# Blanking the record slots of a sparse-graph and mixture-of-experts layer by copies in main memory early on, in place of clearing the unused ones in the last block

## The chip, the cores and the metric

The kernel runs on one core of a Trainium2 chip. A core has a matrix engine (TensorE, PE in the rows), a vector engine (VectorE, DVE), a scalar engine (ScalarE, ACT), a general engine (GpSimd, POOL) and a sync engine (SyncE, SP), and 16 DMA engines between main memory (HBM) and the on-chip memory (SBUF). DMAs are issued from SP, ACT or POOL and wait in a queue for each issuer. Times are microseconds (us) of the device; less is better.

## The reference, cut to what matters

```python
# x: (10000, 128), adj: (10000, 10000), 8 experts, 128 -> 512 -> 128
b = layernorm(x) @ W_user.T + b_user
x = x + relu(adj @ (item_feat @ W_item.T + b_item) + b)          # the graph part
t = layernorm(x)
probs = softmax(t @ gate_w + gate_b); idx = argmax(probs); prb = probs[idx]
pos = (cumsum(one_hot(idx), axis=0) * one_hot(idx)).sum(-1) - 1   # place of a token at its expert
kept = pos < C                                                    # C = ceil(1.25 * 10000 / 8) = 1563
buf[idx, pos] = t                                                 # (8, C, 128), zero where no token came
y = relu(buf @ w1 + b1) @ w2 + b2
x = x + nan_to_num(y[idx, pos] * prb * kept)
```

The graph part reads the 400 MB of `adj` once. The second part sends each token to one expert.

## The kernel before

**The graph part.** The 10,000 users are worked off in 20 blocks of 500 (`BLOCKS`, `BLOCK`). A block is 20 groups of four 128-row chunks of the transposed `adj` (the last group is shorter). For each group SP loads 1 MB into a ring of ten buffers, `raw` (L414), as soon as PE is done with the group that stood there ten groups before (`lo_used`). ACT casts it to `a_hi` (L545, a ring of four), DVE subtracts the cast from the original, `a_lo` (L746), and PE multiplies: two products with `a_hi` (L1210, L1212) and, one group later, one with `a_lo` (L1221). A float32 product is so made of three passes. Each engine's program is written out by hand: the numbers `g == ...` in each `body` say after which group a side task stands. Four blocks are written out ahead (`PEEL`), then a loop of two blocks a turn, then two blocks written out.

**The side tasks of a block.** A block behind, PE turns the finished users (`turn_x1`, L1256), ACT takes them to `rec` (`take_x1`, L563), DVE and POOL form mean and 1/sqrt (`x1_variance`, `x1_scale` L1103, `x1_offset`), DVE chooses the expert (`choose`, `pick`), PE counts (`count`, `total`, L1269), and DVE works out each token's slot (`assign`, `settle`). Two blocks behind, POOL writes the tokens' records (128 values, gate, 1/sqrt, offset, token number: 528 bytes) to their slots in main memory, `rec_d`, by four indirect DMAs (`scatter`, L1111), and writes tokens past the capacity straight to `out` (`pass_on`, L1117).

**The slots.** `rec_d` has 8 x `SLOTS_E` rows. The second part reads it in whole units of up to 496 slots, so a slot to which no token came must hold a blank record: zeros and a token number beyond all tokens, whose result is then dropped. Before, this is done in the last block, once the counts of the first 17 blocks are known: DVE finds which runs of 14 slots no token has begun (`find_unused`) and where the started run's empty slots are (`find_edges`); POOL fills a zero tile (`set_zeros`, L1124, L1126), writes it over the unused runs by eight indirect DMAs (`clear_slots`, L1142) and over the edges by one (`clear_edges`, L1134), waits for all of them, and only then scatters the last three blocks.

**The second part.** The experts are worked off by falling count. Of the first expert two units are loaded within the last block. The order of the others, and with it all further loads, needs the total over all tokens: `find_rest` on DVE, which waits for PE's `total` (L1269) of the last block, and sets `order_ready` for SP (L490). SP then loads weights (`load_w1` L451, `load_w2` L457) and records (`load_rec` L472). POOL writes the results (L1178).

Of the kernel before, what the change touches and what calls it, by code (L numbers as in the profile page):

```python
# [18 lines left out]
TP = 125  # L19
# [36 lines left out]
RUN = 14  # L56
RUNS = 120
SLOTS_E = RUNS * RUN
assert SLOTS_E >= max(UNIT_END)
SLOTS = EXPERTS * SLOTS_E  # L60
EDGE = EXPERTS * RUN
assert max(RUNS, EDGE) <= TP
# [19 lines left out]
for _name, _n in (("ident", HID), ("gate_w", EXPERTS), ("w_user", HID), ("tri", TP), ("rev", TILES * EXPERTS), ("tok", 2 * TILES),  # L82
                  ("gate_b", TILES * EXPERTS),
                  ("run_at", 1), ("run_no", EXPERTS), ("edge_of", EXPERTS),
                  ("starts", RUNS), ("edge_no", 1), ("edge_at", 1), ("b_user", 1),
                  ("unit_end", UNITS_E)):
    COLS[_name] = (_at, _at + _n)
    _at += _n
# [3 lines left out]
def build(nc, adj_m, adj_r, items_t, x, x_t, consts, item_consts, w1, w2, rec_d, out):  # L92
    ctx = ExitStack()
    with ctx:  # L94
# [13 lines left out]
        def const(name, rows=128):  # L108
# [14 lines left out]
        zeros = h_raw[:, 0:RUN * REC]  # L123
# [47 lines left out]
        used = sb("used", [RUNS, EXPERTS])  # L171
        clear_runs = sb("clear_runs", [RUNS, EXPERTS], U32)
        cut_of = sb("cut_of", [EDGE, EXPERTS])
        begun = h_raw[0:EDGE, RUN * REC:RUN * REC + RUNS]
        edge, runs_begun, edge_no, edge_slot, taken = (sb(name, [EDGE, 1]) for name in
                                                       ("edge", "runs_begun", "edge_no", "edge_slot", "taken"))
        clear_edge = sb("clear_edge", [EDGE, 1], U32)
# [38 lines left out]
        order_rest = clear_runs[0:1, :]  # L216
        lead = used[0:1, :]
# [18 lines left out]
        zeros_set = sem("zeros_set")  # L236
        total_done = sem("total_done")
        clear_runs_ready = sem("clear_runs_ready")
        clear_edge_ready = sem("clear_edge_ready")
        runs_cleared = sem("runs_cleared")  # L240
        edges_cleared = sem("edges_cleared")
# [42 lines left out]
        dve_unused_chain = sem("dve_unused_chain")  # L284
# [229 lines left out]
        def _(act):  # L514
# [11 lines left out]

            def h_high(g):
# [178 lines left out]
        def _(dve):  # L706
# [4 lines left out]
            unused_chain = Chain(dve, dve_unused_chain, 9)  # L711
# [116 lines left out]
            def find_unused():  # L828

                dve.wait_ge(total_done, 1)  # L830
                unused_chain.round(0)
                unused_chain.link(v.tensor_scalar(cut[:, :], ps_total, float(CAP), None, ALU.min))
                unused_chain.did(v.tensor_scalar(used[:, :], cut[0:RUNS, :], const("run_at", RUNS), BEYOND,
                                                 ALU.is_gt, ALU.mult))
                unused_chain.link(v.tensor_tensor(cut_of[:, :], cut[0:EDGE, :], const("edge_of", EDGE), ALU.mult))
                unused_chain.link(v.tensor_reduce(edge[:, :], cut_of[:, :], AX.X, ALU.add))
                v.tensor_tensor(clear_runs[:, :], used[:, :], const("run_no", RUNS),
                                ALU.add).then_inc(clear_runs_ready, 1)

            def find_edges():  # L840

                dve.wait_ge(hi_used, (BLOCKS - 1) * GROUPS + 4)
                unused_chain.link(v.tensor_scalar(begun[:, :], const("starts", EDGE), edge[:, :], None, ALU.is_lt))
                unused_chain.link(v.tensor_reduce(runs_begun[:, :], begun[:, :], AX.X, ALU.add))
                unused_chain.did(v.tensor_scalar(edge_no[:, :], runs_begun[:, :], float(RUN), const("edge_no", EDGE),
                                                 ALU.mult, ALU.add))
                unused_chain.link(v.tensor_scalar(edge_slot[:, :], runs_begun[:, :], float(RUN),
                                                  const("edge_at", EDGE), ALU.mult, ALU.add))
                unused_chain.link(v.tensor_tensor(taken[:, :], edge[:, :], edge_no[:, :], ALU.is_gt))
                v.scalar_tensor_tensor(out=clear_edge[:, :], in0=taken[:, :], scalar=BEYOND,  # L850
                                       in1=edge_slot[:, :], op0=ALU.mult, op1=ALU.add).then_inc(clear_edge_ready, 1)
# [42 lines left out]
            def find_rest():  # L894
# [8 lines left out]
                dve.wait_ge(runs_cleared, EXPERTS * 16)  # L903
                dve.wait_ge(edges_cleared, 16)
# [41 lines left out]
            def body(i, q):  # L946
                b = i * 2 + q
                fixed = isinstance(b, int)
                for g in range(GROUPS):
# [35 lines left out]
                    if g == 12 and fixed and b == BLOCKS - 2:  # L985
                        find_unused()
# [105 lines left out]
        def _(pool):  # L1092
# [28 lines left out]
            def set_zeros():  # L1121

                pool.wait_ge(hi_used, (BLOCKS - 1) * GROUPS + 4)
                p.memset(zeros[0:TP, :], 0.0).then_inc(zeros_set, 1)  # L1124
                pool.wait_ge(zeros_set, 1)
# [325 lines left out]
```

## Time and profile before

| | |
|---|---|
| median of 3 runs | 1350.68 us (1349.1 to 1350.9) |
| the profiled execution | 1349.38 us, of which its span is 1347.6 us |
| busy: PE, DVE, ACT, POOL | 97%, 88%, 70%, 40% of the span |
| moved | 441.52 MB, mean 328 GB/s |
| granted TensorE clock | 0.99 of full speed |

Busy shares are averages over a long stretch of 20 blocks and a tail of some 200 us; matmuls are pipelined and their ends modelled, so PE counts as busy also where it only keeps pace. In the rows below, L-numbers are lines of the kernel before, "<-" names what released an instruction, "issue" is time in which nothing in the profile was waited for, and SPq is SP's own sequencer.

### The profile page before, as it was taken

The page shows a single profiled execution, that of the slowest core. Times are in us where ns is not written, and L with a number is a line of the kernel's source. Part 1 is how long each engine was busy: PE and PEld are TensorE (multiplying, and loading weights), DVE is VectorE, ACT ScalarE, POOL GpSimd, SP SyncE. Part 2 cuts the span into 40 slices and gives each one's busy share as a digit, 9 for nine tenths or more (in the row PEclk, how much of TensorE's full clock was granted, in tenths as well). Part 3 has the DMA queues.
Part 4 walks back from the last instruction along what each step waited for, and adds up shares of the span by engine and source line. Part 5 has one row for each costly group of instructions (what it writes and reads, how often), then busy time and mean ns, then how long its engine had stood idle before and what let it go on. Part 6 is the DMA issues. An engine that isn't in the chain of part 4 may idle for free. (4 is left out here: it accounts for less than half of the span.)

```text
span 1347.6 us, 19376 instructions
## 1 busy us (share of the span) xinstructions
PE 1308.6 (97%) x6026; PEld 1077.9 (80%) x6026; DVE 1179.6 (88%) x1828; ACT 941.7 (70%) x918; POOL 533.2 (40%) x332
## 2 busy tenths in 40 slices
PE   7999999999999999999999999999999999799993
PEld 6888888888888888888888888888888888577772
DVE  7999989898898998989989899898898988577774
ACT  4777767767677676776767768767677676587771
POOL 0001063250431514415134052350532636777887
PEclk9999999999999999999999999999999999899997
DMA  8999999999999999999999999999999995343310
GB/s 322 358 379 407 413 399 398 375 378 386 366 381 370 374 392 367 381 377 371 386 366 376 380 375 374 378 373 385 370 378 379 368 369 226 102 113 91 78 46 4
DMA packets 96743, 441.52 MB, mean 328 GB/s; under 512 B 26601, under 2 KB 34551, under 8 KB 96695
## 3 DMA queue, kind: packets, MB, share of 16 engines
q1 hardware_dynamic: 68815, 417.83, 81.3%
q0 software_dynamic: 21920, 12.86, 3.8%
q10 hardware_dynamic: 5960, 10.24, 2.3%
q8 instruction: 24, 0.39, 0.1%
q14 instruction: 24, 0.20, 0.0%
HBM read 427.77 MB, written 23.83 MB: 335 GB/s over the span
## 5 line engine op out<-in xcount | busy, mean ns | idle before, releaser
L746 DVE TENSOR_TENSOR a_lo<-raw,a_hi 128x2000 fp32r<-128x2000 f32 (+1 forms) x400 | 864.0, 2187 | 76.3 <-ACT a_hi L545 74.4
L545 ACT CAST a_hi<-raw 128x2000 fp32r<-128x2000 f32 (+1 forms) x400 | 724.0, 1827 | 272.6 <-PE bank L1212 170.9
L1210 PE MATMUL bank<-a_hi,h_hi 128*128 128x500 f32 x1560 | 613.3, 393 | 0.7 <-issue 0.7
L1212 PE MATMUL bank<-a_hi,h_lo 128*128 128x500 f32 x1560 | 606.0, 388 | 0.0
L1221 PE MATMUL bank<-a_lo,h_hi 128*128 128x500 f32 x1560 | 418.1, 389 | 0.0
L1210 PEld LDWEIGHTS bank<-a_hi,h_hi 128*128 128x128 f32 x1560 | 293.5, 188 | 59.1 <-issue 1.3
L1221 PEld LDWEIGHTS bank<-a_lo,h_hi 128*128 128x128 f32 x1560 | 293.2, 188 | 58.9
L1212 PEld LDWEIGHTS bank<-a_hi,h_lo 128*128 128x128 f32 x1560 | 294.0, 188 | 56.7
L1103 POOL TENSOR_TENSOR late<-ve,neghalf 125x4 f32<-125x4 f32 x20 | 55.3, 2765 | 620.1 <-DVE ve L763 620.1
L1178 POOL DMA_INDIRECT out<-raw x101 | 138.8, 1374 | 42.0 <-issue 31.3
L1117 POOL DMA_INDIRECT out<-late,kept_out x76 | 134.7, 1772 | 23.1 <-issue 23.1
L1111 POOL DMA_INDIRECT records<-late,slot x80 | 134.2, 1678 | 22.9 <-issue 22.9
L1328 PE MATMUL bank<-raw 128*128 128x372 f32 (+5 forms) x248 | 90.3, 507 | 0.9 <-ACT raw L663 0.9
L1328 PEld LDWEIGHTS bank<-raw 128*128 128x128 f32 x248 | 45.7, 194 | 28.9 <-issue 15.4
L1099 POOL TENSOR_TENSOR xrs<-xve,neghalf 125x4 f32<-125x4 f32 x20 | 28.9, 1446 | 93.6 <-DVE xve L763 93.2
L655 ACT ACTIVATE raw<-bank,raw 128x372 f32<-128x372 f32 (+5 forms) x124 | 63.6, 592 | 1.6 <-PE bank L1319 1.3
L636 ACT ACTIVATE raw<-raw 124x128 f32<-124x128 f32 (+4 forms) x101 | 42.2, 492 | 7.0 <-DMA raw<-records 7.0
L663 ACT ACTIVATE raw<-bank,raw 128x372 f32<-128x372 f32 (+5 forms) x31 | 18.3, 592 | 39.2 <-PE bank L1328 37.0
L1317 PE MATMUL bank<-h_lo 128*128 128x372 f32 (+5 forms) x124 | 45.6, 368 | 0.0
L1318 PE MATMUL bank<-h_lo 128*128 128x372 f32 (+5 forms) x124 | 42.7, 344 | 0.0
L1319 PE MATMUL bank<-h_lo 128*128 128x372 f32 (+5 forms) x124 | 42.5, 343 | 0.0
L1041 DVE TENSOR_TENSOR raw<-bank,raw 124x384 f32<-124x384 f32 (+5 forms) x31 | 18.3, 591 | 22.9 <-PE bank L1339 22.6
(147 smaller groups left out, 830.3 us busy)
## 6 DMA issues: line engine op xcount, KB each, us to landing
raw<-adj_m SPq DMA_DIRECT2D x380, 1000.0 KB
raw<-adj_m SPq DMA_DIRECT2D x20, 500.0 KB
xT<-x_t ACTq DMA_DIRECT2D x20, 250.0 KB
late<-items_t SPq DMA_DIRECT2D x19, 256.0 KB, 4.9
xb<-x ACTq DMA_DIRECT2D x20, 224.0 KB
raw<-records SPq DMA_DIRECT2D x14, 191.8 KB
raw<-w SPq DMA_DIRECT2D x8, 258.5 KB
raw<-w SPq DMA_DIRECT2D x8, 256.0 KB
```

The costliest lines, as they stand in the source:

```text
L545: last = nc.scalar.copy(a_hi[:, g % HI_RING, 0:m], raw[:, g % RAW, 0:m])
L655: nc.scalar.activation(hm[:, n % HM_RING, f, 0:m], ps_mid[f][:, 0:m], ACT.Relu, bias=bias_of(n, f)).then_inc(hm_ready, 1)
L746: last = v.tensor_tensor(a_lo[:, g % RAW, 0:m], raw[:, g % RAW, 0:m], a_hi[:, g % HI_RING, 0:m].bitcast(F32), ALU.subtract)
L1103: p.tensor_tensor(rec[:, q, :, C_RSTD:C_RSTD + 1], ve[:, :].unsqueeze(2), neghalf[:, :].unsqueeze(2), ALU.pow).then_inc(rstd_ready, 1)
L1111: p.indirect_dma_start(rec_d, bass.IndirectOffsetOnAxis(ap=slot[:, q, j:j + 1], axis=0), rec[:, q, j, :], None, bounds_check=SLOTS - 1, oo ...
L1117: p.indirect_dma_start(out, bass.IndirectOffsetOnAxis(ap=kept_out[:, q, j:j + 1], axis=0), rec[:, q, j, 0:HID], None, bounds_check=USERS - ...
L1178: p.indirect_dma_start(out, bass.IndirectOffsetOnAxis(ap=tokq[0:slot_rows(n), n % YRING, j:j + 1].bitcast(U32), axis=0), yout[0:slot_rows( ...
L1210: nc.tensor.matmul(acc[q][:, 0:BLOCK], h_hi[:, k * HID:(k + 1) * HID], a, start=(k == 0), stop=False)
L1212: last = nc.tensor.matmul(acc[q][:, 0:BLOCK], h_lo[:, k * HID:(k + 1) * HID], a, start=False, stop=False)
L1221: last = nc.tensor.matmul(acc[q][:, 0:BLOCK], h_hi[:, k * HID:(k + 1) * HID], a_lo[:, g % RAW, c * BLOCK:(c + 1) * BLOCK], start=False, st ...
L1317: nc.tensor.matmul(to, w1_hi[:, w, cols], x2q_hi[:, n % 2, 0:m], start=True, stop=False)
L1328: last = nc.tensor.matmul(ps_y[:, 0:m], wb2[:, w, f * HID:(f + 1) * HID], hm[:, n % HM_RING, f, 0:m], start=(f == 0), stop=(f == FC - 1))
```

## The change

Each slot of every expert is made blank before a token comes to it. A new input `blank` (8 x 198 records, 836 KB) holds blank records. `lay_blank(k)`, issued by ACT, copies it within main memory to slots 198 k to 198 k + 197 of each of the eight experts; there are eight such copies, 6.7 MB in all, three in the second block (`b == 1`), three in the third and two in the fourth. POOL waits for three copies before it scatters block 0 (`blanked[0]`), for three more before block 1, and for the last two before it goes on to the loop. `SLOTS_E` goes from 1680 to 1584.

The clearing goes: `set_zeros`, `clear_slots`, `clear_edges`, `find_edges`, four of the five steps of `find_unused` (now `find_kept`), their waits and 139 columns of constants. In the last block POOL now scatters and passes on in the order of all other blocks.

```diff
-RUN = 14
-RUNS = 120
-SLOTS_E = RUNS * RUN
+BLANKS = 8
+BLANK = -(-max(UNIT_END) // (2 * BLANKS)) * 2
+SLOTS_E = BLANKS * BLANK
+BLANK_AT = {(1, 1): 0, (1, 7): 1, (1, 13): 2, (2, 2): 3, (2, 9): 4, (2, 16): 5, (3, 2): 6, (3, 9): 7}
...
+            def lay_blank(k, done):
+
+                slots = rec_d.rearrange("(e r) c -> e r c", e=EXPERTS)[:, k * BLANK:(k + 1) * BLANK, :]
+                act.dma_start(slots.rearrange("e (h r) c -> e h (r c)", h=2),
+                              blank.rearrange("e (h r) c -> e h (r c)", h=2)).then_inc(done, 16)
...
                 for g in range(GROUPS):
                     high(b, g)
+                    if fixed and (b, g) in BLANK_AT:
+                        lay_blank(BLANK_AT[b, g], blanked[b - 1])
...
             def find_rest():
...
                 dve.wait_ge(total_done, 2)
-                dve.wait_ge(runs_cleared, EXPERTS * 16)
-                dve.wait_ge(edges_cleared, 16)
...
                         if g == 6:
                             x1_variance(b - 1, 0)
-                            find_edges()
...
             def body(i, q):
                 b = i * 2 + q
                 fixed = isinstance(b, int)
                 if not fixed or b > 0:
                     x1_scale(b - 1, 1 - q)
-                if is_last(b):
-                    set_zeros()
-                    clear_slots()
-                    clear_edges()
-                    pool.wait_ge(slots_ready, b - 1)
-                    pass_on(q)
-                    pool.wait_ge(edges_cleared, 16)
-                    pool.wait_ge(runs_cleared, EXPERTS * 16)
+                if fixed and 1 < b < PEEL:
+                    pool.wait_ge(blanked[b - 2], 3 * 16)
                 if not fixed or b > 1:
                     scatter(b - 2, q)
-                if not fixed or 1 < b < BLOCKS - 1:
                     pass_on(q)
+                if fixed and b == PEEL - 1:
+                    pool.wait_ge(blanked[2], 2 * 16)
                 if not fixed or b < BLOCKS - 1:
                     x_scale(b + 1)
...
             scatter(BLOCKS - 2, 0)
+            pass_on(0)
             x1_scale(BLOCKS - 1, 1)
-            pass_on(0)
             scatter(BLOCKS - 1, 1)
```

On ACT, in the second block, these rows stood between the casts of its groups 1 to 9 before:

```order
L545 CAST a_hi<-raw 128x2000 [waits lo_ready,hi_used,raw_loaded1]
L545 CAST a_hi<-raw 128x2000 [waits lo_ready,hi_used,raw_loaded2]
...
L545 CAST a_hi<-raw 128x2000 [waits lo_ready,hi_used,raw_loaded7]
L545 CAST a_hi<-raw 128x2000 [waits lo_ready,hi_used,raw_loaded8]
L521 DMA xb<-x 112x512 [waits xl_ready]
L521 DMA xb<-x 13x512
```

And these stand there now (line numbers of the changed kernel; 8x2x13068 is the shape of the copy, experts by halves by values):

```order
L537 CAST a_hi<-raw 128x2000 [waits lo_ready,hi_used,raw_loaded1]
L516 DMA records<-blank 8x2x13068
L537 CAST a_hi<-raw 128x2000 [waits lo_ready,hi_used,raw_loaded2]
...
L537 CAST a_hi<-raw 128x2000 [waits lo_ready,hi_used,raw_loaded7]
L516 DMA records<-blank 8x2x13068
L537 CAST a_hi<-raw 128x2000 [waits lo_ready,hi_used,raw_loaded8]
L507 DMA xb<-x 112x512 [waits xl_ready]
L507 DMA xb<-x 13x512
```

Nothing is taken away there; a copy without a wait of its own is put in behind a cast, and the third of the block stands in the same way behind group 13.

On POOL, from the start of the last block to the end of the scatters, before:

```order
L1103 TENSOR_TENSOR late<-ve,neghalf 125x4 [waits var_ready]
L1124 MEMSET h_raw 125x1848 [waits hi_used]
L1126 MEMSET h_raw 125x14 [waits zeros_set]
L1142 DMA records<-h_raw,clear_runs 960x1848 [waits clear_runs_ready,zeros_set]
L1142 DMA records<-h_raw,clear_runs 960x1848 x7
L1134 DMA records<-h_raw,clear_edge 13440x132 [waits clear_edge_ready]
L1117 DMA out<-late,kept_out 10000x128 [waits slots_ready]
L1117 DMA out<-late,kept_out 10000x128 x3
L390 TENSOR_TENSOR carrier_pool<-one 125x1 [waits slots_ready,runs_cleared,edges_cleared]
L1111 DMA records<-late,slot 13440x132 x4
L390 TENSOR_TENSOR carrier_pool<-one 125x1 [waits slots_ready]
L1103 TENSOR_TENSOR late<-ve,neghalf 125x4 [waits var_ready]
```

And now:

```order
L1075 TENSOR_TENSOR late<-ve,neghalf 125x4 [waits var_ready]
L376 TENSOR_TENSOR carrier_pool<-one 125x1 [waits slots_ready]
L1083 DMA records<-late,slot 12672x132 x4
L1089 DMA out<-late,kept_out 10000x128 x4
L376 TENSOR_TENSOR carrier_pool<-one 125x1 [waits slots_ready]
L1083 DMA records<-late,slot 12672x132 x4
L1089 DMA out<-late,kept_out 10000x128 x4
L1075 TENSOR_TENSOR late<-ve,neghalf 125x4 [waits var_ready]
```

Two memsets, nine indirect DMAs and the wait for their landing are gone ahead of the last `x1_scale` (the last row of each); the two scatters stand earlier, and the last `pass_on(0)` has come ahead of that `x1_scale`.

## Rows read from the trace of the kernel before

**Rows 1.** The page: span, and the DMA engines' busy tenths in 40 slices

```profile
span 1347.6 us, 19376 instructions
...
DMA  8999999999999999999999999999999995343310
```

**Rows 2.** Waits of PE: engine, line, waited for, us in total, times, longest

```profile
PE bank L1269 <- DVE run L826: 2.7, 1, 2.7
```

**Rows 3.** Timeline of PE, one side task in two blocks: start, us, what

```profile
101.56 1.09 PE L1256 MATMUL bank<-cst,gnn 128*125 128x136 f32 x8
156.99 1.09 PE L1256 MATMUL bank<-cst,gnn 128*125 128x136 f32 x8
```

**Rows 4.** Waits of ACT between 120 and 150 us

```profile
ACT a_hi L545 <- DMA raw<-adj_m: 5.5, 8, 1.0
```

**Rows 5.** Stretches of 57 us: engines' busy time, PEclk, DMA share, GB/s

```profile
114.00:171.00 57.00, 57.00 (x260) 47.57 (x259) 54.25 (x74) 43.69 (x33) 9.21 (x4) 1.00 1.01 413
171.00:228.00 57.00, 57.00 (x260) 47.56 (x260) 52.23 (x74) 40.95 (x31) 22.44 (x13) 1.00 1.02 401
228.00:285.00 57.00, 57.00 (x260) 47.57 (x260) 52.17 (x72) 40.39 (x32) 22.24 (x13) 1.00 1.00 381
285.00:342.00 57.00, 57.00 (x260) 47.56 (x260) 52.10 (x74) 41.19 (x31) 21.11 (x12) 1.00 0.99 377
```

**Rows 6.** Timeline, second block's group 11: its cast and PE's first product

```profile
112.04 1.88 ACT L545 CAST a_hi<-raw 128x2000 fp32r<-128x2000 f32 x1 [1.01 <-DMA raw<-adj_m]
...
116.50 0.38 PE L1210 MATMUL bank<-a_hi,h_hi 128*128 128x500 f32 x1
```

**Rows 7.** Timeline, last block's group 0: load issued, PE's first product

```profile
1061.97 0.34 SPq L414 DMA_DIRECT2D raw<-adj_m  x1
...
1083.27 0.39 PE L1210 MATMUL bank<-a_hi,h_hi 128*128 128x500 f32 x1
```

**Rows 8.** DMA issues of the page: KB each, us from issue to landing

```profile
cst<-consts SPq DMA_DIRECT2D x1, 302.5 KB, 4.2
```

**Rows 9.** Half-microsecond stretches in the tail, record loads pending; columns as in rows 5

```profile
1172.00:1172.50 0.50, 0.50 (x2) 0.29 (x1) 0.03 (x1) 0.00 (x0) 0.20 (x2) 0.50 0.43 94
...
1175.00:1175.50 0.50, 0.00 (x0) 0.00 (x0) 0.00 (x0) 0.50 (x2) 0.29 (x1) 1.00 0.42 147
```

**Rows 10.** Timeline of POOL in the last block

```profile
1103.60 1.06 POOL L1142 DMA_INDIRECT records<-h_raw,clear_runs  x1 [0.88 <-POOL h_raw L1126]
...
1122.52 3.09 POOL L1117 DMA_INDIRECT out<-late,kept_out  x1 [0.30 <-issue]
...
1138.54 0.19 POOL L390 TENSOR_TENSOR carrier_pool<-one 125x1 f32<-125x1 f32 x1 [6.48 <-DMA records<-h_raw,clear_edge]
...
1151.20 1.06 POOL L1103 TENSOR_TENSOR late<-ve,neghalf 125x4 f32<-125x4 f32 x1
```

**Rows 11.** Timeline of the other engines in and behind the last block

```profile
1106.95 0.16 DVE L943 SCALAR_TENSOR_TENSOR slot<-drop,slotf 125x4 uint32<-125x4 f32 x1
...
1147.02 0.65 ACT L563 COPY late<-bank 125x256 f32<-125x256 f32 x2 [2.71 <-DMA records<-late,slot]
...
1149.02 0.17 DVE L763 TENSOR_SCALAR ve<-mv 125x4 f32<-125x4 f32 x1
1149.93 0.68 ACT L663 ACTIVATE raw<-bank,raw 128x496 f32<-128x496 f32 x1 [0.40 <-issue]
...
1151.76 0.47 PE L1328 MATMUL bank<-raw 128*128 128x372 f32 x1
...
1154.90 0.27 PE L1269 MATMUL bank<-run,one_r 125*125 125x8 f32 x1 [2.67 <-DVE run L826]
```

**Rows 12.** The page's groups: line, op, count, busy us, mean ns, idle before

```profile
L1117 POOL DMA_INDIRECT out<-late,kept_out x76 | 134.7, 1772 | 23.1 <-issue 23.1
```

**Rows 13.** The chain that ended last, pieces of it: start, us, what

```profile
1160.26 0.46 SPq L491
...
1169.87 4.84 DMA raw<-records
```

More of the change, by code:

```diff
@@ L55 @@
 assert all(UNIT_END[RANK_AT[r + 1] - 1] >= MOST[r] for r in range(EXPERTS)) and UNIT <= 512
-RUN = 14
-RUNS = 120
-SLOTS_E = RUNS * RUN
-assert SLOTS_E >= max(UNIT_END)
+BLANKS = 8
+BLANK = -(-max(UNIT_END) // (2 * BLANKS)) * 2
+SLOTS_E = BLANKS * BLANK
 SLOTS = EXPERTS * SLOTS_E
-EDGE = EXPERTS * RUN
-assert max(RUNS, EDGE) <= TP
+BLANK_AT = {(1, 1): 0, (1, 7): 1, (1, 13): 2, (2, 2): 3, (2, 9): 4, (2, 16): 5, (3, 2): 6, (3, 9): 7}
+assert 3 * BLANK >= BLOCK and 6 * BLANK >= 2 * BLOCK and BLANKS * BLANK >= 3 * BLOCK
 BODY = 8
@@ L83 @@
                   ("gate_b", TILES * EXPERTS),
-                  ("run_at", 1), ("run_no", EXPERTS), ("edge_of", EXPERTS),
-                  ("starts", RUNS), ("edge_no", 1), ("edge_at", 1), ("b_user", 1),
+                  ("b_user", 1),
                   ("unit_end", UNITS_E)):
@@ L89, with build @@
 NCONST = _at
[L92 removed]
+def build(nc, adj_m, adj_r, items_t, x, x_t, consts, item_consts, w1, w2, blank, rec_d, out):
     ctx = ExitStack()
@@ L170, in build @@
         cut = sb("cut", [TP, EXPERTS])
[L171 to L177, printed above, removed]
         base = sb("base", [TP, TILES])
@@ L215, in build @@
         order = sb("order", [1, 1], U32)
-        order_rest = clear_runs[0:1, :]
-        lead = used[0:1, :]
+        order_rest = sb("order_rest", [1, EXPERTS], U32)[:, :]
+        lead = sb("lead", [1, EXPERTS])
         landed_at = sb("landed_at", [1, BODY], U32)
@@ L235, in build @@
         consts_loaded = sem("consts_loaded")
-        zeros_set = sem("zeros_set")
         total_done = sem("total_done")
[L238 to L241, printed above, removed]
+        blanked = [sem(f"blanked{i}") for i in range(3)]
         scattered = [sem(f"scattered{i}") for i in range(2)]
@@ L283, in build @@
         dve_chain = sem("dve_chain")
-        dve_unused_chain = sem("dve_unused_chain")
+        dve_kept_chain = sem("dve_kept_chain")
         x_chain_done = sem("x_chain_done")
@@ L826, in pick, with find_kept @@
                 v.tensor_tensor(run[:, 3, :], run[:, 2, :].bitcast(F32), oh[:, 3, :], ALU.add).then_inc(run_ready, 1)
-            def find_unused():
+            def find_kept():
                 dve.wait_ge(total_done, 1)
[L831 to L851, printed above, removed]
+                kept_chain.round(0)
+                kept_chain.link(v.tensor_scalar(cut[:, :], ps_total, float(CAP), None, ALU.min))
             number = rev[0:1, 0, :]
@@ L985, in body @@
                     if g == 12 and fixed and b == BLOCKS - 2:
-                        find_unused()
+                        find_kept()
                     if g == 13 and (not fixed or 0 < b < BLOCKS - 1):
@@ L1416 @@
     e = np.arange(EXPERTS)
-    put("run_at", (np.arange(RUNS) * RUN).astype(np.float32)[:, None])
-    put("run_no", (e[None, :] * (SLOTS_E // RUN) + np.arange(RUNS)[:, None]).astype(np.float32))
-    r = np.arange(EDGE)
-    put("edge_of", (r[:, None] // RUN == e[None, :]).astype(np.float32))
-    put("starts", np.tile((np.arange(RUNS) * RUN).astype(np.float32), (EDGE, 1)))
-    put("edge_no", (r % RUN - RUN).astype(np.float32)[:, None])
-    put("edge_at", (r // RUN * SLOTS_E + r % RUN - RUN).astype(np.float32)[:, None])
     put("unit_end", np.minimum(UNIT_END[:UNITS_E], CAP)[None, :].astype(np.float32))
     put("b_user", np.asarray(L0_gnn_b_user).reshape(HID, 1))
+    blank = np.zeros((EXPERTS, BLANK, REC), np.float32)
+    blank.view(np.uint32)[:, :, C_TOK] = NO_TOKEN
     arrays = {
@@ L1441 @@
             np.asarray(L0_ffn_b2).reshape(EXPERTS, HID, 1)], axis=2),
+        "blank": blank,
     }
```

22 lines of the change are left out of this document (1 added, 21 removed).

## The prediction

> **What bounds the kernel now.** I read the page first: the span is 1347.6 us, and the DMA engines are busy at nine tenths for 33 of 40 slices, the graph part, and far less in the tail [rows 1]. So two things may bound the first 1,140 us: PE or the stream of `adj`. The timeline of PE settles it. The same side task comes 55.43 us after itself, from the second block on [rows 3], and the waits of PE show nothing in the graph part: what the clearing can touch is one wait of 2.7 us in the tail, for the counts of the last block [rows 2]. PE sets the pace.
>
> The DMA engines are close behind, however. Until 150 us ACT still waits for loads [rows 4], and in the 57 us from 114 us on the engines are full (share 1.01) at 413 GB/s; then 401, 381, and from 285 us on 377, which is what PE consumes [rows 5]. So the stream starts late, catches up at its own limit of 413 GB/s, and has its ten buffers full only at some 250 us. The second to fourth block, where the copies go, are the stretch in which it has not yet caught up. That is the fact on which the forecast rests.
>
> How much slack the stream has there: in the second block, the cast of group 11 waited for its load, ran from 112.04 to 113.92 us, and PE took the group at 116.50: 2.6 us [rows 6]. From then on slack grows by what the engines move beyond 377 GB/s [rows 5]: (413 - 377) x 57 = 2.05 MB by 171 us, worth 5.0 us at 413 GB/s; (401 - 377) x 57 = 1.37 MB, worth 3.3 us, by 228 us; 0.5 us more by 285 us. That makes 7.6 us at 171, about 9.1 at 196 and 10.9 at 228, 11.4 in the end. The other way round, a load of the last block was issued at 1061.97, and PE took its group at 1083.27, 21.3 us later [rows 7]. Of these 1.9 are the cast [rows 6], and a load takes 2.5 us for its 1.02 MB and some 3.5 us beside it (4.2 us for 302.5 KB less 0.7 for its bytes [rows 8]): 13.4 us are left. I take 12 us of slack behind the fourth block.
>
> **The change, part by part.**
>
> *The copies.* There are eight of 836,352 bytes (8 experts x 198 slots x 528 bytes), read and written in main memory. No row of before shows a DMA with both ends there, so I bound it. From below: they cost nothing if the engines had room beside the loads; but they are at a share of 1.01 in this very stretch, so this is only the edge. If they spread over all 16 engines as the loads of `adj` do, a copy takes 836,352 / 413 GB/s = 2.03 us of all engines. What speaks against that is the shape, 8 x 2 x 13068, with 8 outermost, not 128 rows. The nearest rows for a shape that does not fall into 16 equal parts are the record loads of 124 rows: with three of them on their way, the engines' share is 0.42 to 0.43 at 94 to 147 GB/s [rows 9]. So the split follows the outer count, and I take eight engines. One engine moves 413 / 16 / 1.01 = 25.6 GB/s, its 104,544 bytes take 4.09 us, and as each load of `adj` needs all 16 engines, the stream falls back by 4.1 us a copy. From above: if an engine needs as long again to write to main memory as to read from it, 8.2 us a copy.
>
> The Trainium skill, "DMA: Bandwidth & Descriptors", section "Why a DMA increments its semaphore by 16 and not by 1", has a rule for this: a DMA from SP or ACT runs on the largest number of engines up to 16 that divides the outermost dimensions of both sides. By it, 124 rows use 4 engines, which the trace agrees with (share well under one half), and the copy uses 8. By all 16 the sum below would come to +2 us, by the rule to +18.
>
> *What they cost PE.* The eight copies take 8 x 4.09 = 32.7 us from the stream, and 12 us of that are slack: PE stalls 20.7 us in all. It builds up by copies: behind the third (some 119 us) 12.3 less 3.2 = 9 us, behind the sixth (179 us) 24.5 less 8.1 = 16 us, then 21. Each stall of PE gives slack back once only, so they don't add beyond this; from the fifth block on the stream catches up unnoticed. A stall pushes everything behind it. On ACT the issue itself is cheap and the casts wait anyway. The rows of `x` for the next block stand behind a copy in ACT's queue and are wanted nine groups later, 25 us.
>
> *POOL's waits for the copies.* `scatter` of block 0 comes in the third block, over 40 us behind the third copy, and so for the next. The last wait stands ahead of `x_scale(4)`, at the fourth block's end, some ten groups behind the last copy. I cost them at nothing; were they late, the scatter would be, and it has a block's time until `rec` is filled again.
>
> *The clearing.* POOL begins it at 1103.60, the late `pass_on` at 1122.52, and waits until 1138.54 for the clears to land; so the two scatters end at 1151.2, and only then does the last `x1_scale` run, at 1151.20 [rows 10]. Its input was there at 1149.19, and ACT's `take_x1` ahead of that had waited 2.71 us for a scatter to land, until 1147.02 [rows 11]. With the clearing gone, the scatter of block 17 can start when its slots are known, at 1107.1 us [rows 11], and 16 indirect DMAs at 2.07 us (1.77 and 0.30 of issue [rows 12]) end at 1140.3, ahead of the 1146.5 at which `x1_scale` is then wanted. `take_x1` starts 2.7 us sooner, `x1_scale` another 2.0, so the choice of experts is 4.7 us sooner ready.
>
> But PE is late next: `total` (1154.90, after a wait of 2.67 us) stands behind the second product of unit 1, which begins when ACT's `take_y` (1149.93 to 1150.61) is done and ends at 1152.23 [rows 11]. That does not move. So 1154.90 becomes 1152.25, a gain of 2.65 us. From there the chain runs through DVE, SP at 1160.26 and the record loads at 1169.87 [rows 13], with nothing of another origin in between, so the whole tail moves by 2.65 us.
>
> *The rest.* DVE loses ten small steps in its two last blocks, where PE does not wait for it: nothing. 71 KB less of constants at the start: 0.2 us.
>
> The sum: +20.7 - 2.65 - 0.2 = +17.9 us on the profiled execution's own 1349.4 us (span 1347.6 to 1365.5). It lies 1.3 us under the median of the runs; on the median, 1368.6. I say 1368.
>
> **The rivals.**
>
> *A byte copied within main memory costs its engine twice*, once for reading and once for writing. For it: the loads have one end in SBUF, and nothing here shows both ends on one memory. Against it: an engine at 25.6 GB/s reads and writes at once already. Then 8 x 8.2 = 65.4, less 12 of slack, is 53.4 us of stall, and with -2.85 the time is 1350.7 + 50.6 = 1401 us. The Trainium skill, same page, section "Latency and other measured facts", gives 214 GB/s for copies between HBM tensors; its measured load is about twice as fast. No run here shows that yet.
>
> *The copies spread over all 16 engines.* Then 8 x 2.03 = 16.3 us. The tight place is behind the seventh copy (196 us): 14.2 less 9.1 = 5.1 us of stall. 1350.7 + 5.1 - 2.85 = 1353 us, 0.17% more. Half-speed copies on 16 engines give the main forecast again.
>
> *The copies are hidden, and the kernel gets faster.* It decides if a copy takes less than some 1.1 us from the stream while three are laid in the second block, or 1.5 us over all eight. Then only the tail counts: 1350.7 - 2.85 = 1347.9 us, 0.21% less. For it speaks that PE has no stall there now and the ring is ten groups deep; against it the full engines at 413 GB/s.
>
> *The tail gains nothing*, as POOL is not done with its indirect DMAs by 1146.5: 2.65 us more in each case, which the ranges hold.
>
> **How the numbers follow.** The measurement can tell about 0.2%, 2.7 us, from no change. Eight engines at load speed, or 16 at half: 0.47, likeliest, 1368 us, own range 1361 to 1378 (slack 9 to 15 us, a local bunching of DVE's or ACT's work on top, copies up to a quarter slower than loads). Eight engines at half speed: 0.33, 1390 to 1404. All 16 at load speed: 0.11, mostly within 0.2%. Hidden: 0.07, half of it faster by over 0.2%. Something else, slower: 0.02. The first two hold 8 in 10, so the range goes from 1358 to 1404. Faster 0.05, same 0.11, slower 0.84.
>
> **What would show it.** The stretches of 57 us should show PE's distance between the same side task above 55.43 us in the second to fourth blocks, adding up to some 21 us, ACT waiting for loads of `adj` up to some 300 us, and 55.43 again later. GB/s in these stretches should fall under 400 although there is more to move, since eight engines do all the copying. In the tail, POOL's last `x1_scale` should follow its input at once, and the wait of PE at `total` be gone. The forecast is wrong if the copies come at 16 engines' speed, if a copy takes 8 us of the stream, or if the stream had room that the share of 1.01 hides.

## The result and the profile after

| | before | after |
|---|---|---|
| median of 4 runs each | 1349.89 us (1348.1 to 1350.9) | 1366.49 us (1365.51 to 1367.98) |
| the profiled execution, its span | 1349.38, 1347.6 us | 1365.51, 1363.7 us |
| TensorE clock granted over the span | 0.99 | 0.988 |

The ratio is 1.0128 (95% interval 1.0115 to 1.0140): the change costs 16.6 us. The forecast was 1368 us, made of +17.9 on a median of 1350.7 over three runs (a fourth has since brought that down to 1349.89); the span was to grow by 17.9, and grew by 16.1.

First the page of the changed kernel (its line numbers are used below: the copy is L516, the cast L537, PE's products L1151, L1153, L1162 and L1169, the side task `turn_x1` L1197, `total` L1210, `x1_scale` L1075). The rows with tenths have 40 slices; the last is the queue of ACT's DMAs: packets, MB, share of 16 engines.

```profile
span 1363.7 us, 19354 instructions
...
PEclk9989998999999999999999999999999999999997
DMA  8999999999999999999999999999999995243310
GB/s 335 344 360 409 405 371 361 374 393 392 381 394 381 383 379 374 390 363 381 374 372 386 370 374 380 369 379 376 373 389 366 379 373 199 75 111 97 79 45 4
...
q10 hardware_dynamic: 6152, 16.93, 3.6%
```

PE's granted clock has two dips that it did not have before, in the third and seventh slice (68 to 102 us, 205 to 239 us), and the GB/s of the sixth to eighth slice, 371, 361 and 374, lie under those of the fourth and fifth though there is more to move. The queue of ACT has 192 packets more than before (5960 then), 24 for each copy.

The same side task of PE in the second to fifth block and in the last one; its distance was 55.43 us and its first and last start 101.56 and 1143.44 us before [rows 3]:

```profile
107.37 1.09 PE L1197 MATMUL bank<-cst,gnn 128*125 128x136 f32 x8
...
166.83 1.09 PE L1197 MATMUL bank<-cst,gnn 128*125 128x136 f32 x8
...
230.38 1.09 PE L1197 MATMUL bank<-cst,gnn 128*125 128x136 f32 x8
...
287.72 1.09 PE L1197 MATMUL bank<-cst,gnn 128*125 128x136 f32 x8
...
1163.40 1.09 PE L1197 MATMUL bank<-cst,gnn 128*125 128x136 f32 x8
```

So PE is 5.8 us late at the first, the next distances are 59.46, 63.55 and 57.34 us, which adds 4.0, 8.1 and 1.9, and 20.0 us stay until the end of the graph part. The whole loss arises in the three blocks with copies.

How far PE had come before the first copy differs by up to 1.8 us from profile to profile of kernels that are alike up to there, and a lateness read off two profiles holds that difference too. It can be taken out. The first product of the second block, ahead of any effect of a copy, after and before:

```profile
84.79 0.39 PE L1151 MATMUL bank<-a_hi,h_hi 128*128 128x500 f32 x1
```

```profile
85.49 0.39 PE L1210 MATMUL bank<-a_hi,h_hi 128*128 128x500 f32 x1
```

PE was 0.7 us ahead here, so the copies cost it 20.7 us rather than 20.0. Below, a lateness "from PE's own start" is counted in this way, from this block's second group on, or from its first where a copy has already held up the second. From the second group to the last side task the kernel before takes 1055.48 us, and so do, to the hundredth, the two experiments in which no copy stalls PE.

The waits of PE (engine, line, waited for: us in total, times, longest), where the graph part had none before [rows 2]:

```profile
PE bank L1151 <- ACT a_hi L537: 9.9, 6, 3.0
...
PE bank L1169 <- DMA h_hi<-h_hi: 4.0, 1, 4.0
```

And who ACT waited for in the whole span, then between 360 and 420 us:

```profile
ACT a_hi L537 <- DMA raw<-adj_m: 99.1, 81, 5.8
```

```profile
ACT a_hi L537 <- DMA raw<-adj_m: 7.0, 8, 1.4
```

PE waits for casts, ACT for loads of `adj`: 99.1 us over the span against 28.9 before. The last of these waits lie between 360 and 420 us; so long the stream had not caught up.

The stretches of 57 us, columns as in [rows 5]:

```profile
57.00:114.00 57.00, 52.76 (x249) 43.80 (x248) 48.88 (x49) 37.72 (x32) 2.94 (x1) 0.94 0.95 363
114.00:171.00 57.00, 53.52 (x243) 44.08 (x242) 46.79 (x57) 38.21 (x30) 5.86 (x2) 1.00 1.00 406
171.00:228.00 57.00, 52.36 (x221) 42.47 (x220) 45.49 (x69) 33.52 (x24) 20.71 (x11) 0.94 0.95 364
228.00:285.00 57.00, 55.35 (x253) 45.88 (x251) 50.46 (x72) 40.32 (x31) 22.70 (x11) 1.00 0.99 382
285.00:342.00 57.00, 57.00 (x260) 47.59 (x260) 54.58 (x74) 44.67 (x37) 20.09 (x11) 1.00 1.01 389
```

From 114 us on PE's products fall from 260 a stretch to 243, 221 and 253, while the engines move 406, 364 and 382 GB/s where it was 413, 401 and 381 [rows 5]. More to move, and less moved: some engines stood idle while others copied, as the next rows show for the first copy.

What the first copy did, closer. `h_hi<-h_hi` is the second of two transfers of 8 KB within SBUF that pack the short last chunk, which PE multiplies in the second block for the first time. Start, us, engine, what, and in brackets the wait:

```profile
83.27 0.83 ACTq L516 DMA_DIRECT2D records<-blank  x1
...
83.57 0.58 SPq L416 DMA_DIRECT2D h_hi<-h_hi  x1
...
91.22 0.79 PE L1169 MATMUL bank<-a_hi,h_hi 128*128 128x500 f32 x1 [4.01 <-DMA h_hi<-h_hi]
...
91.81 0.62 PE L1151 MATMUL bank<-a_hi,h_hi 128*128 128x500 f32 x1
...
93.36 1.86 ACT L537 CAST a_hi<-raw 128x2000 fp32r<-128x2000 f32 x1 [5.83 <-DMA raw<-adj_m]
```

And the stretch within PE's wait, columns as before:

```profile
88.00:90.00 2.00, 0.00 (x0) 0.00 (x0) 2.00 (x2) 0.00 (x0) 0.00 (x0) 0.84 0.48 196
```

PE did nothing for 4.0 us; in these 2 us of them the DMA engines were at a share of 0.48 and moved 196 GB/s: half of them worked. Before, the same 2 us had a share of 1.03 and 432 GB/s. The small transfer, issued 0.3 us behind the copy, landed after 7.6 us, where it had taken 2.2 before. Then PE's products take 0.62 us in place of 0.39: the granted clock is at its lower level, 1.2 GHz, for 6.8 us, from 89.4 to 96.2 us, and once more from 205.4 us on, around a wait of 3.02 us that ends at 206.42.

The tail. POOL's last `pass_on`, ACT's `take_x1`, the input of `x1_scale`, itself, and PE's `total`; they answer to [rows 10, 11]:

```profile
1160.62 1.19 POOL L1089 DMA_INDIRECT out<-late,kept_out  x1 [0.31 <-issue]
...
1164.53 0.65 ACT L555 COPY late<-bank 125x256 f32<-125x256 f32 x2 [0.25 <-PE bank L1197]
...
1166.53 0.17 DVE L757 TENSOR_SCALAR ve<-mv 125x4 f32<-125x4 f32 x1
...
1166.79 1.04 POOL L1075 TENSOR_TENSOR late<-ve,neghalf 125x4 f32<-125x4 f32 x1 [4.98 <-DVE ve L757]
...
1171.75 0.46 PE L1210 MATMUL bank<-run,one_r 125*125 125x8 f32 x1
```

POOL is done 5 us before its `x1_scale` is wanted, ACT's wait for a landing scatter is gone, and `total` has no wait. From the side task to `total` it took 11.46 us before (1143.44 to 1154.90) and takes 8.35 now: 3.1 us gained. To the end of the span it is 20.0 - 16.1 = 3.9 us. The other 0.8 us could be the clock's, but that is not shown. Before, PE's wait of 2.67 us was followed by this (its own trace, columns as before):

```profile
1156.00:1160.00 4.00, 4.00 (x15) 2.83 (x13) 3.54 (x24) 1.44 (x4) 3.32 (x4) 0.57 0.13 26
```

and the same place after shows a granted clock of 1.00:

```profile
1172.00:1176.00 4.00, 3.66 (x24) 2.81 (x23) 3.08 (x20) 2.46 (x6) 0.87 (x2) 1.00 0.02 4
```

Before, there was a second stretch of this kind at 1170 to 1174 us, together 6.8 us at the lower clock; after, there is none in the tail. Against the clock as the cause speaks that the two experiments below with one and with two copies, which keep the clearing, have 10.2 us of it in the tail, and take 204.0 and 203.9 us from the side task to the end of the span, no longer than the 204.2 of the kernel before.

### The profile page after: what moved, and what is told of

The parts are those of the page before. It is cut to its first block, busy times and chain, and to the rows that moved or that the text cites. A ratio compares the mean times of both kernels' runs of the same rounds, so it can differ in the third digit from the quotient of the medians.

```text
span 1363.7 us, 19354 instructions
## 1 busy us (share of the span) xinstructions
PE 1311.6 (96%) x6026; PEld 1077.7 (79%) x6026; DVE 1180.6 (87%) x1818; ACT 943.4 (69%) x918; POOL 527.4 (39%) x321
## 4 chain that ended last, share of the span: by engine, by line
PE 86%; DMA 8%; DVE 2%; issue 2%; ACT 1%; POOL 1%; SPq 1%; POOLq 0%; ACTq 0%
PE bank L1151 24%; PE bank L1162 24%; PE bank L1153 23%; DMA raw<-adj_m 6%; PE bank L1269 5%; PE bank L1258 2%; PE bank L1259 1%; PE bank L1260 1%; PE bank L1197 1%; PE bank L1134 1%; ACT a_hi L537 1%; DVE a_lo L740 1%; POOL out L1119 1%; PE bank L1246 1%; PE bank L1280 1%
## 5 line engine op out<-in xcount | busy, mean ns | idle before, releaser
L537 ACT CAST a_hi<-raw 128x2000 fp32r<-128x2000 f32 (+1 forms) x400 | 725.3, 1826 | 293.7 <-PE bank L1153 138.2
L1151 PE MATMUL bank<-a_hi,h_hi 128*128 128x500 f32 x1560 | 615.5, 395 | 10.3 <-ACT a_hi L537 9.9
L1153 PE MATMUL bank<-a_hi,h_lo 128*128 128x500 f32 x1560 | 607.5, 389 | 0.0
L1162 PE MATMUL bank<-a_lo,h_hi 128*128 128x500 f32 x1560 | 419.3, 389 | 0.0
L1151 PEld LDWEIGHTS bank<-a_hi,h_hi 128*128 128x128 f32 x1560 | 294.6, 189 | 71.4 <-ACT a_hi L537 12.3
L1162 PEld LDWEIGHTS bank<-a_lo,h_hi 128*128 128x128 f32 x1560 | 294.2, 189 | 59.4
L1153 PEld LDWEIGHTS bank<-a_hi,h_lo 128*128 128x128 f32 x1560 | 295.0, 189 | 56.8
L1075 POOL TENSOR_TENSOR late<-ve,neghalf 125x4 f32<-125x4 f32 x20 | 53.3, 2667 | 638.3 <-DVE ve L757 638.3
L1083 POOL DMA_INDIRECT records<-late,slot x80 | 142.7, 1784 | 22.9 <-issue 22.9
L1089 POOL DMA_INDIRECT out<-late,kept_out x76 | 138.9, 1828 | 23.2 <-issue 23.2
L657 ACT ACTIVATE raw<-bank,raw 128x372 f32<-128x372 f32 (+5 forms) x31 | 18.4, 592 | 40.6 <-PE bank L1269 40.6
```

Source lines behind the costliest of these rows:

```text
L537: last = nc.scalar.copy(a_hi[:, g % HI_RING, 0:m], raw[:, g % RAW, 0:m])
L1083: p.indirect_dma_start(rec_d, bass.IndirectOffsetOnAxis(ap=slot[:, q, j:j + 1], axis=0), rec[:, q, j, :], None, bounds_check=SLOTS - 1, oo ...
L1089: p.indirect_dma_start(out, bass.IndirectOffsetOnAxis(ap=kept_out[:, q, j:j + 1], axis=0), rec[:, q, j, 0:HID], None, bounds_check=USERS - ...
L1151: nc.tensor.matmul(acc[q][:, 0:BLOCK], h_hi[:, k * HID:(k + 1) * HID], a, start=(k == 0), stop=False)
L1153: last = nc.tensor.matmul(acc[q][:, 0:BLOCK], h_lo[:, k * HID:(k + 1) * HID], a, start=False, stop=False)
L1162: last = nc.tensor.matmul(acc[q][:, 0:BLOCK], h_hi[:, k * HID:(k + 1) * HID], a_lo[:, g % RAW, c * BLOCK:(c + 1) * BLOCK], start=False, st ...
```

## The experiments

Two theories stood against each other; both grant that it is the copies that cost. **A, bytes per engine against the stream's slack:** a copy occupies eight of 16 engines for 4 us, every load of `adj` needs all 16, and PE pays what the sum of the copies exceeds the slack by, wherever a copy stands. **B, a local harm:** what costs is where and in how long pieces the copies come: the small packing transfers behind the 52 KB pieces of the first copy, PE's wait of 4 us for them and the clock that falls after it are a loss that a better place or smaller pieces would avoid. What A says of the engines stands in the packet records of the changed kernel: a copy goes out as 16 pieces of 52,272 bytes, eight on their way at a time (for a moment nine in the first copy), and eight arrivals report its end (16 + 8 are the 24 packets above). The median piece takes 1.93 us, which is 27.1 GB/s an engine; those of the first copy took 2.2 to 3.0 us.

The experiments' medians are over 4 to 10 runs, with 13 runs of the kernel before beside the first four (median 1349.01) and 26 beside the last four (1349.6).

### The copies alone, clearing kept

```diff
+BLANK = 198
+BLANK_AT = {(1, 1): 0, (1, 7): 1, (1, 13): 2, (2, 2): 3, (2, 9): 4, (2, 16): 5, (3, 2): 6, (3, 9): 7}
...
+                    if fixed and (b, g) in BLANK_AT:
+                        lay_blank(BLANK_AT[b, g], blanked[b - 1])
...
+                if fixed and 1 < b < PEEL:
+                    pool.wait_ge(blanked[b - 2], 3 * 16)
```

(in the kernel before, with the last wait of the change too.)

> The kernel before with the eight copies put in and the clearing of the last block kept, so it pays for both and the copies' whole price is seen alone. Theory A (the copies stall PE in the second to fourth block by some 20 us, the missing clearing gives some 4 us back in the tail): about 20 us over the kernel before, 1370 us, PE's distance as in the changed kernel up to the tail, and the wait of 2.7 us at the count still there. Rival B (the copies cost 16 us and the tail gives nothing back): 1366 us, like the changed kernel.

Measured: 1367.1 us, ratio 1.0132 (1.0115 to 1.0149). Waits of PE, and the last block's side task:

```profile
PE bank L1224 <- ACT a_hi L553: 13.9, 9, 2.8
...
PE bank L1283 <- DVE run L836: 2.7, 1, 2.7
```

```profile
1161.49 1.09 PE L1270 MATMUL bank<-cst,gnn 128*125 128x136 f32 x8
```

All of the loss comes with the copies (PE 1161.49 - 1143.44 = 18.0 us late, 18.1 from its own start, span 1365.3), and the wait at `total` is back. The time alone would not part the two theories: against the 1349.01 us measured beside it, it is 18.1 us more, where A had 20 and B 16. The wait at `total` does, as B has the tail give nothing.

The first copy cost PE only 2.1 us here, and there was no wait for the packing transfer. That wait hangs on the order of two issues, which was the other one in this run:

```profile
84.27 0.58 SPq L433 DMA_DIRECT2D h_hi<-h_hi  x1
...
84.35 0.83 ACTq L532 DMA_DIRECT2D records<-blank  x1
```

The small transfer was issued 0.08 us ahead of the copy and landed after 2.8 us; in the changed kernel it came 0.3 us behind the copy and took 7.6. Nothing in the program orders the two, as they stand in different queues. In every profile with a copy at this place it goes the same way: PE waits long for the transfer where it was issued behind the copy, and 0.6 us or not at all where it was ahead. Why the eight copies together cost 2 to 3 us less than in the changed kernel stays open: the run with the first copy later, below, has nearly no such wait and is as late as the changed kernel.

### The same bytes over 16 engines

```diff
-BLANKS = 8
-BLANK = -(-max(UNIT_END) // (2 * BLANKS)) * 2
+BLANKS = 9
+BLANK = -(-max(UNIT_END) // (16 * BLANKS)) * 16
-BLANK_AT = {(1, 1): 0, (1, 7): 1, (1, 13): 2, (2, 2): 3, (2, 9): 4, (2, 16): 5, (3, 2): 6, (3, 9): 7}
+BLANK_AT = {(1, 1): 0, (1, 7): 1, (1, 13): 2, (2, 2): 3, (2, 9): 4, (2, 16): 5, (3, 2): 6, (3, 9): 7, (3, 16): 8}
-                act.dma_start(slots.rearrange("e (h r) c -> e h (r c)", h=2),
-                              blank.rearrange("e (h r) c -> e h (r c)", h=2)).then_inc(done, 16)
+                act.dma_start(slots.rearrange("e (h r) c -> h e (r c)", h=16),
+                              blank.rearrange("e (h r) c -> h e (r c)", h=16)).then_inc(done, 16)
```

> The changed kernel with nine copies of 176 slots an expert in place of eight of 198, the same bytes in all, with 16 outermost (16 x 8 x 1452), at the same places and a ninth behind the fourth block's group 16. Theory A (a transfer whose outermost count is 8 runs on eight engines, and the stream waits for these): all 16 engines share the copy, which takes 2 us of the stream instead of 4; of 16.3 us some 11 are slack; PE stalls 5 us, and with 4 us back in the tail it is level with the kernel before, 1348 to 1353 us. Rival B (the bytes matter, not the engines they run on, or the long pieces of 52 KB): 1366 us as the changed kernel. If the first copy's own stall, by the small transfers that pack the last chunk, stays whole: 4 us more, 1356 us.

(POOL's last wait is for three copies in place of two.)

Measured: 1350.13 us, ratio 1.0009 (0.9999 to 1.0019). PE's waits, the last side task, and the page's row on the copies (count, KB each, us to landing):

```profile
PE bank L1151 <- ACT a_hi L537: 1.4, 3, 0.7
```

```profile
1146.94 1.09 PE L1197 MATMUL bank<-cst,gnn 128*125 128x136 f32 x8
```

```profile
records<-blank ACTq DMA_DIRECT2D x9, 726.0 KB, 9.5
```

The same 6.7 MB, with 16 outermost in place of 8, cost 3.5 us (3.9 from PE's own start) in place of 20, against 5.1 worked out for this rival before. It is the strongest single test. Besides the number of engines it changes two things: there are nine copies, each 11% smaller, the last of them in a place of its own, and the pieces are shorter, 5,808 bytes for 52,272, which an experiment below takes alone. The Trainium skill, "DMA: Bandwidth & Descriptors", section "Why a DMA increments its semaphore by 16 and not by 1", states that the number of engines is the largest up to 16 that divides the outermost dimensions of both sides. The traces agree with it: eight arrivals a copy for 8 x 2 x 13068, 16 a copy for 16 x 8 x 1452.

### The first copy three groups later

```diff
-BLANK_AT = {(1, 1): 0, (1, 7): 1, (1, 13): 2, (2, 2): 3, (2, 9): 4, (2, 16): 5, (3, 2): 6, (3, 9): 7}
+BLANK_AT = {(1, 4): 0, (1, 7): 1, (1, 13): 2, (2, 2): 3, (2, 9): 4, (2, 16): 5, (3, 2): 6, (3, 9): 7}
```

> The changed kernel with the first copy behind the second block's group 4 in place of 1. Theory A (what counts is the sum of the copies against the stream's slack; a stall early on spares one later): the 4 us wait of PE for the 8 KB transfers goes, later stalls grow by as much, and the time stays within 2 us of the changed kernel, 1365 to 1367 us. Rival B (each stall adds, with the clock that falls behind it): 5 to 6 us less, 1361 us.

Measured: 1366.35 us, ratio 1.0121 (1.0098 to 1.0144).

```profile
PE bank L1169 <- DMA h_hi<-h_hi: 0.3, 1, 0.3
```

```profile
1163.35 1.09 PE L1197 MATMUL bank<-cst,gnn 128*125 128x136 f32 x8
```

The wait for the packing transfer is all but gone, 4.0 to 0.3 us, and PE is just as late at the end (1163.35 against 1163.40; from its own start 20.9 against 20.7): what the first copy does not take at 87 us, the others take later. B falls as far as the place is concerned. A stall there is not an extra, but the same debt called in early.

### Pieces of 4,752 bytes on the same eight engines

```diff
-                              blank.rearrange("e (h r) c -> e h (r c)", h=2)).then_inc(done, 16)
+                              blank.rearrange("e (h r) c -> e h (r c)", h=2),
+                              max_dma_last_dim=4752).then_inc(done, 16)
```

> The changed kernel with each copy cut into pieces of 4,752 bytes (8 x 22 x 1188), still 8 outermost. Theory A (bytes per engine set the price): within 2 us of the changed kernel, 1364 to 1368 us. Rival B (the long pieces of 52 KB hold an engine for 2 us at a time, so that loads and above all the small packing transfers wait behind them): PE no longer waits 4 us for the 8 KB transfers in the second block, and the time falls by 4 us or more.

Measured: 1363.14 us, ratio 1.0100 (1.0083 to 1.0117).

```profile
PE bank L1170 <- DMA h_hi<-h_hi: 2.0, 1, 2.0
```

```profile
1162.04 1.09 PE L1198 MATMUL bank<-cst,gnn 128*125 128x136 f32 x8
```

Less than with long pieces: 3.3 us by the medians, 1.4 us by PE's lateness (2.2 from its own start), and the intervals of the two ratios just touch. So the length of the pieces is worth at most one to three microseconds; the profile of the copies alone, with long pieces, was as little late, so that by the profiles it may be nothing. That PE's wait for the 8 KB transfer fell from 4.0 to 2.0 us is one profile each: in both the transfer was issued 0.3 to 0.4 us behind the copy. Against the kernel with 16 outermost, whose pieces are about as short (5,808 bytes) but lie on all 16 engines, 1363.14 - 1350.13 = 13 us remain for the number of engines. The time lies 0.9 us under A's range and 0.7 us short of the fall that B asked for.

### The last two copies alone, and the first alone

Both are the kernel before, clearing kept, with the copies named, their input, and POOL's wait for them:

```diff
+BLANK_AT = {(3, 2): 6, (3, 9): 7}
```

> The kernel before, with its clearing, and only the last two of the eight copies put in (fourth block, groups 2 and 9, on eight engines as in the changed kernel). Theory A (the stream's slack pays first): they take 7.8 us of the stream where 9 to 12 us of slack stand, so PE does not stall and the time is that of the kernel before within 1 us. Rival B (a copy's price falls on PE wherever it lies): 2 x 2.5 = 5 us more, 1354 us.

```diff
+BLANK_AT = {(1, 1): 0}
```

> The kernel before, with its clearing, and only the first of the eight copies put in (second block, group 1). Theory A (next to no slack stands there): PE stalls 2 us or more in the second block, up to 7 us where the small packing transfers fall behind the copy and the clock drops, and as a stall is not given back, the time is 2 to 7 us over the kernel before, 1351 to 1356 us, though the copy takes only 4 us of one of 20 blocks' streams. Rival B (one copy of 1/8 of the bytes costs 1/8 of 20 us or nothing): 1349 to 1351.5 us.

Measured, the two in the fourth block: 1349.24 us, ratio 0.9996 (0.9987 to 1.0005). The copies were issued at 192.8 and 210.6 us. PE's side task before and behind them, two blocks apart:

```profile
155.85 1.09 PE L1268 MATMUL bank<-cst,gnn 128*125 128x136 f32 x8
...
266.72 1.09 PE L1268 MATMUL bank<-cst,gnn 128*125 128x136 f32 x8
```

That is 110.87 us, twice 55.43, as without them. Two copies on eight engines are free where, by the working of the prediction, 9 to 11 us of slack stand ahead of them.

Measured, the first alone: 1351.59 us, ratio 1.0012 (1.0002 to 1.0022).

```profile
PE bank L1222 <- ACT a_hi L553: 2.1, 2, 1.9
```

```profile
103.94 1.09 PE L1268 MATMUL bank<-cst,gnn 128*125 128x136 f32 x8
```

```profile
1145.82 1.09 PE L1268 MATMUL bank<-cst,gnn 128*125 128x136 f32 x8
```

PE is 2.4 us later than before at both (2.2 from its own start), so what the first copy takes is never given back, and one copy alone, in the place where the slack is least, costs about 2 us of its 4.1. The time lies just above B's range, and its interval reaches down into it; it is PE's wait of 2.1 us, where the kernel before has none, that decides.

### Sixteen engines, spread as slack allows

```diff
-PEEL = 4
+PEEL = 6
-BLANK_AT = {(1, 1): 0, (1, 7): 1, (1, 13): 2, (2, 2): 3, (2, 9): 4, (2, 16): 5, (3, 2): 6, (3, 9): 7}
+BLANK_AT = {(1, 6): 0, (1, 12): 1, (1, 18): 2, (2, 6): 3, (2, 13): 4, (3, 0): 5, (3, 8): 6, (3, 16): 7, (4, 4): 8}
...
-                        lay_blank(BLANK_AT[b, g], blanked[b - 1])
+                        lay_blank(BLANK_AT[b, g], blanked[BLANK_AT[b, g] // 3])
-                if fixed and 1 < b < PEEL:
+                if fixed and 1 < b < 5:
                     pool.wait_ge(blanked[b - 2], 3 * 16)
```

(with the nine copies over 16 engines, and without the wait behind the fourth block.)

> The changed kernel with nine copies on 16 engines (16 x 8 x 1452) as before, laid later and wider apart: three in the second block from group 6 on, two in the third, three in the fourth and the last in the fifth, with six blocks written out in place of four. Theory A (a stall is the bytes laid so far less what the stream has caught up): half a block more before the last copy is 2 us more slack, PE stalls 1.5 us in place of the 3.4 us seen with the nine at the earlier places, the tail gives 3 to 4 us back, and the kernel comes to 1347 to 1348 us, 1.5 to 2 us under the kernel before. Rival B (the stall depends on each copy's own push, not on the sum): 3 us or more of stall again and no gain, 1349 to 1350 us.

Measured: 1347.13 us, ratio 0.9980 (0.9970 to 0.9991): quicker than both kernels.

```profile
1145.39 1.09 PE L1195 MATMUL bank<-cst,gnn 128*125 128x136 f32 x8
```

PE is 1.9 us late where it was 3.5 with the tighter places (2.7 and 3.9 from its own start), and the tail gives back 3.4 (span 1346.1, 1.5 less than before). So the time came out as A had it, but the stall did not: 2.7 us is nearer to B's 3 than to A's 1.5, and 3.4 less 2.7 explains only 0.7 of the 2.5 us by which the median lies under that of the kernel before. The rest stays open, and no run had the six written-out blocks alone. Still, the idea of the change was sound; its price was not.

### The last x1_scale ahead of the scatter, nothing else

```diff
-            scatter(BLOCKS - 2, 0)
             x1_scale(BLOCKS - 1, 1)
+            scatter(BLOCKS - 2, 0)
             pass_on(0)
```

> The kernel before, with its clearing and no copies; only the last x1_scale of POOL is put ahead of the scatter of block 18. Theory A (in the tail the chain goes through this x1_scale, which stood behind the scatter until 1151.2 though its input was there at 1149.2): the choice of experts is 2 us sooner, PE's wait of 2.7 us at the count shrinks to 0.7, and the time falls by 2 us, to 1347 us. Rival B (the scatter of block 18, now 3 us later, holds back the record loads of the tail): no change or slower.

Measured: 1347.5 us, ratio 0.9974 (0.9963 to 0.9985).

```profile
PE bank L1269 <- DVE run L826: 1.3, 1, 1.3
```

```profile
1147.67 0.65 ACT L563 COPY late<-bank 125x256 f32<-125x256 f32 x2 [4.00 <-DMA records<-late,slot]
...
1149.93 1.04 POOL L1103 TENSOR_TENSOR late<-ve,neghalf 125x4 f32<-125x4 f32 x1 [4.21 <-DVE ve L763]
```

In the kernel before, with clearing and without any copy, one step of POOL in another place makes its `x1_scale` follow its input at once and halves the wait at `total`; 0.7 us was forecast for it, but ACT's wait for the scatter is longer here, 4.00 us for 2.71. From the side task to the end of the span this kernel takes 1.1 us less than before, by the medians the whole is 2.1 us less. The time is not to be told from that of the kernel with nine spread copies: what the change nets even in its best form here is to be had without it. It is less than the 3.9 us that the removal gives in the tail by itself.

## Why the prediction came out as it did

*What bounds it, and the slack.* Right, and the runs bear the size out: the first copy alone costs 2 us of 4.1, and two copies in the fourth block cost nothing, so that at least some 8 us of slack stood there. The nine copies on 16 engines are 16.2 us of the stream at 413 GB/s and cost PE 3.5 to 3.9, which leaves 12.3 to 12.7 for the slack, where I took 12. (The page has 32 slices at nine tenths and one at eight, where I wrote 33; nothing rests on it.)

*Eight engines at load speed, 4.09 us a copy.* Right: 27.1 GB/s an engine in the packets against the 25.6 assumed, half of the engines' share in PE's first wait. The rival of twice the time is refuted by the same packets. The row that led me to eight engines was read too loosely, though: a share of 0.42 to 0.43 is seven of 16 engines, not the four that 124 rows would use, as loads of weights and POOL's writes ran beside them. The packet records of the same trace have it plainer: from 1199 to 1201.5 us, with one record load on its way, four or five of its pieces run at a time, and four arrivals end it.

The Trainium skill, "DMA: Bandwidth & Descriptors", section "Latency and other measured facts", has 214 GB/s for copies between HBM tensors. If that were the rate over 16 engines here, the nine copies would have taken 31 us from the stream, an estimate by that figure, and PE would have stalled for some 19 us of them. It stalled for 3.5 to 3.9, so the measurement decides otherwise for these long rows.

*The stall of PE, 20.7 us.* Measured 20.0 against the trace of before, 20.7 from PE's own start; 18 with the copies alone. Its course came near too. I had 9 us behind the third copy and 16 behind the sixth; PE began the third block 148.39 - 140.70 = 7.7 us late, and the fourth, behind the sixth copy, 213.71 - 196.14 = 17.6. Only the start was missed: 5.8 us stood at 107 us already, behind one copy. Two things there I had not named, the packing transfer that PE needed at 87 us and the fall of its clock; the run with the first copy moved shows that they change when the debt is paid, and not its sum.

*No cost at ACT and POOL.* Right. ACT's queue took 0.7 to 0.8 us for an issue, beside a cast; POOL shows no wait for a copy.

*The tail, 2.65 us.* This is the term that was mis-sized: 3.9 us by the trace, 3.1 of them up to `total`. I had `total` follow a product of unit 1 at 8.8 us behind the side task; it came at 8.35. The 0.8 us behind `total` stay open: I left the clock out, but that it costs them is not shown. In the two kernels with 16 engines the tail gains 3.1 and 3.4. The mechanism, that POOL is done in time, was as worked out: its last DMA ended at 1161.8, 5 us ahead of need, where 1140.3 + 20 was forecast.

*Constants, 0.2 us.* Lies within the 1.8 us by which starts differ; nothing shown.

*Signs to look for.* PE's distances and the vanished wait came as said. ACT's waits for loads lasted to some 420 us, not 300: after the fourth block the stream made up only 389 - 377 = 12 GB/s, not the 24 to 36 of the second and third. And of the stretches one, from 114 to 171 us, had 406 GB/s, not under 400.

The sum in the profile is thus 20.0 - 3.9 = 16.1 against 20.7 - 2.65 - 0.2 = 17.9. Counted from PE's own start it is 20.7 - 3.9 = 16.8. That the stall meets the forecast to a tenth is luck, as its parts are good to about one microsecond. What stays open is 1 to 3 us of the stall: profiles with 14 and 10 us at the lower clock in the graph part (the change, the first copy later) end 20.0 and 19.9 us late (20.7 and 20.9 from PE's own start), those with 3.4 us of it (copies alone, small pieces) 18.0 and 18.6 (18.1 and 18.4). That speaks for the clock costing some of it, but no run changed the clock alone.

## What to carry to other kernels

Where one stream of loads over 16 engines sets the pace, ask of every other DMA how many engines its outermost dimension lets it use, and charge the stream with bytes divided by those engines; here a reordered view of the same bytes took 16 of 20 us away, at most three of them by its shorter pieces. Sum these charges against the stream's slack at each place: a copy that is free in the fourth block costs in the second, and a stall is never repaid while PE sets the pace. And before a wait's cause is removed at a price, try the order of the waiting engine's steps: moving one step of POOL gained as much here, at no price, as the best form of the change.

## What the runs showed of the hardware

- A copy within main memory ran at 27.1 GB/s an engine (52,272 bytes in 1.93 us, the median), no slower than loads into SBUF (8,000 bytes in 0.30 us, 26.5 GB/s).
- A DMA of 8 KB (`h_hi<-h_hi`) landed after 7.6 us when it was issued 0.3 us behind a copy in pieces of 52 KB, after 5.6 us behind one in pieces of 4,752 bytes, and after 2.8 and 3.2 us when it was issued 0.1 and 0.5 us ahead of the copy; without a copy it took 2.2. PE waited 4.0, 2.0, 0 and 0 us for it.
- In an otherwise busy stretch PE's granted clock fell to 0.5 (1.2 GHz) in the course of its waits of 4.0 and 3.0 us and stayed there for 6.8 us each time; its products took 0.62 us in place of 0.39.
